# Moving GpSimd's masked queries and memsets behind the first group's work in an attention and mixture-of-experts kernel

## The chip, the cores and the metric

The kernel runs on the 8 cores of one Trainium2 chip. Each core takes one sequence of 512 tokens of width 128 and all the weights; the cores exchange nothing. The time is the device time of the slowest core in microseconds (us), the median of the runs. The engines of a core are TensorE (PE in the rows; PEld is its weight load), VectorE (DVE), ScalarE (ACT), GpSimd (POOL) and SyncE (SP), which issues the transfers. They run beside each other and wait for each other by semaphores.

## The reference

Input x is (8, 512, 128). A block of attention and a block of routed experts, each between layer norms, with residuals:

```python
# attention: 16 heads of width 8, relative positions clipped to +-127
Q, K, V = proj(Wq, bq), proj(Wk, bk), proj(Wv, bv)           # of layernorm(x)
scores = (Q @ K.T + einsum('bhid,ijd->bhij', Q, rel_emb)) / sqrt(8)
attn   = softmax(scores);  out = (attn @ V) @ Wo.T + bo
x = x + layernorm(out)

# experts: softmax gate over 32, 4 of 8 groups kept, then the 4 best experts
h = silu(xf @ w1e + b1e) * (xf @ w3e + b3e)                  # for each of 32 experts, inner width 64
y = sum_e weight_e * (h @ w2e + b2e)  +  shared expert of width 128
x = x + layernorm(y)                                         # xf = layernorm(x)
```

## The kernel before

The 512 queries are cut into 64 tiles of 8 queries; a tile holds 8 queries times 16 heads in 128 rows and all 512 keys as columns. Sixteen tiles make a group, so there are 4 groups, numbered 0 to 3. Scores of one tile (`scores(t)`, L1058 and L1063) are two products into one PSUM bank. The content part takes `qc`, queries masked by head so that one product serves four heads, against `k_stack`. The position part takes `qp`, the rows of the queries spread over 8 phases, against `toep`, the relative embeddings laid out as a Toeplitz matrix.

So before a group's scores two masked tensors have to exist:

- `qc` of the group, from `q_stack` by a multiplication with `groupmask` (SBUF to SBUF, fp16).
- TensorE turns `qc` into query rows in PSUM (`query_rows(g)`, L1029), ScalarE copies them to `q_rows` (`take_rows(g)`, L856), and `qp` of the group is `q_rows` times a column of `phase` for each of 8 phases. An instruction for one phase writes one fp16 element in every eight, that is, one every 16 bytes.

For group 0 the work is shared. VectorE makes two of the four heads of `qc` (L601) and four phases of `qp` (L609), GpSimd two heads (L449) and one phase (L456), ScalarE three phases (L869). For groups 1 to 3 GpSimd makes all of both: 4 instructions of 96x512 per group for `qc` (`content_queries`, L424), one of 128x2048 per group for `qp` (`position_queries`, L433). Ahead of these it clears `v_pad`, `zeros` and `gt` (L414 to L416), and behind them it splits the expert weights w1 and w3 into high and low fp16 parts (`split_weights`, L441 and L443). SyncE waits for the first split before it loads w3.

The order on each engine is written out by hand. The loop over t runs TensorE's steps in this order: scores of tile t, transposes of tile t - 3 (L964), then what the table `AT` puts at t, then a step of `mix_values` (L1090), the product of the probabilities of an earlier group with the values. The first mixing step stands at t = 22 and waits for the last `take_rows`. On VectorE a turn is: the negated row maximum of tile t (L625), then the move of the transposed probabilities of tile t - 4 out of PSUM (L632, odd tiles mostly; ScalarE has the even ones, L884). On ScalarE it is the exponential of tile t (L876) and its moves. TensorE has three banks for scores and three for transposes, so the transposes of tile t - 3 can't start before those of tile t - 6 are moved. From t = 24 VectorE also builds tables for later selections (`selections()`): a copy (L614), a reduction (L616) and four casts (L620), all from SBUF to SBUF. They are spread over tiles 24, 25 and 26, behind and ahead of the moves.

In `AT`, `rows` says at which t TensorE does the query rows of groups 1, 2 and 3, and `rows_out` at which t ScalarE copies them. `values` and `values_out` (17 and 18) are the projection of the values and its copy into the cleared `v_pad`.

Of the kernel before, what the change touches and what calls it, by code (L numbers as in the profile page):

```python
# [18 lines left out]
ALU = mybir.AluOpType  # L19
# [3 lines left out]
P = 128  # L23
CORES, SEQ, DIM = 8, 512, 128
HEADS, DK = 16, 8
REL, MAXLEN = 255, 128
NT = SEQ // P
QT = P // HEADS
TILES = SEQ // QT
PER = P // QT  # L30
COLG = 4
HG = HEADS // COLG
ROWS = HG * DK
PARTS = 3
STACK = PARTS * ROWS
# [26 lines left out]
LAG_Y = 4  # L62


AT = dict(rows=(None, 5, 8, 11), rows_out=(None, 6, 9, 12), late=14, late_out=15, values=17, values_out=18,
          out_bias=20, out_bias_out=21, mix=6,
          sums=33, spread=38, attn_out=47, attn=48, project=49, norms=50, normedT=56, normedT_out=56, low=57,
          logits=58, logit_max=59, gate_exp=60, gate=61)
# [7 lines left out]
EARLY = 1  # L76
ALSO_ACT = (47, 49)
WARM = (4, 1, 1, 2, 12)
QC_VEC = 2
QP_SHARE = (4, 7)  # L80
LAST_KEYS_HIGH = (0, 0, 0, 1)
LAST_KEYS_LOW = (0, 1, 3, 6)
NA13 = 4
# [25 lines left out]
def program(nc, x, Wq, bq, Wk, bk, Wv, bv, Wo, bo, rel, gw, gb, w1, b1, w3, b3, w2, b2,  # L109
            sw1, sb1, sw3, sb3, sw2, sb2, out):  # L110
    ctx = ExitStack()
    with ctx:
# [3 lines left out]
        def sem(name):  # L116
            return ctx.enter_context(nc.semaphore(name))
# [4 lines left out]
        groupmask = sb("groupmask", [P, HG])  # L122
        phase_two = sb("phase_two", [P, 2, QT])
        phase = sb("phase", [P, QT])
# [6 lines left out]
        zeros = sb("zeros", [P, EXPERTS])  # L131
        mask_tmp = sb("mask_tmp", [P, HEADS])
        rows = sb("rows", [P, 4, P])
# [27 lines left out]
        q_stack = sb("q_stack", [STACK, COLG, SEQ], F16)  # L161
        k_stack = sb("k_stack", [STACK, COLG, 3, SEQ], F16)
        qc = sb("qc", [STACK, COLG, TILES, HG, QT], F16)
        q_rows = sb("q_rows", [P, NT, PER, HEADS], F16)
        qp = sb("qp", [P, TILES, HEADS, QT], F16)
# [69 lines left out]
        s_ql = sem("queries_low")  # L235
# [7 lines left out]
        s_kept = sem("embedding_lines_stored")  # L243
        s_toep = sem("toeplitz_loaded")
        s_qc0 = sem("first_content_queries_by_vector")
        s_qc0p = sem("first_content_queries_by_gpsimd")
        s_qc = sem("content_queries")
        s_qr = sem("query_rows_in_psum")
        s_qr2 = sem("query_rows")
        s_qp0 = sem("first_position_queries_by_vector")  # L250
        s_qp0a = sem("first_position_queries_by_scalar")
        s_qp0p = sem("first_position_queries_by_gpsimd")
        s_qp = sem("position_queries")
        s_latep = sem("late_weightsT_in_psum")
        s_lateT = sem("late_weightsT")
# [120 lines left out]
        def _(pool):  # L376
            count = [0, 0]

            def mask(ins):

                count[0] += 1
                ins.then_inc(s_mask, 1)
                pool.wait_ge(s_mask, count[0])
# [27 lines left out]

            rstd(0, slice(0, NT), 1)
            mask(pool.memset(ones_row, 1.0))
            mask(pool.memset(v_pad[:, :, :], 0.0))  # L414
            mask(pool.memset(zeros[:, :], 0.0))
            mask(pool.memset(gt[:, :, :, :], 0.0))  # L416
            assert count[0] == N_MASK, count[0]

            def content_queries(g):

# [23 lines left out]
                                   op=ALU.subtract).then_inc(s_w13, 1)  # L444


            pool.wait_ge(s_ql, COLG)
            for h in range(QC_VEC, HG):
                last = pool.tensor_tensor(out=qc[:, :, 0:PER, h, :],  # L449
                                          in0=q_stack[:, :, 0:P].rearrange("p c (t i) -> p c t i", i=QT),  # L450
                                          in1=groupmask[0:STACK, h:h + 1].unsqueeze(2).unsqueeze(3)
                                          .to_broadcast([STACK, COLG, PER, QT]), op=ALU.mult)
            last.then_inc(s_qc0p, 1)
            pool.wait_ge(s_qr2, 1)
            for i in range(QP_SHARE[1], QT):
                last = pool.tensor_tensor(out=qp[:, 0:PER, :, i], in0=q_rows[:, 0, :, :],  # L456
                                          in1=phase[:, i:i + 1].unsqueeze(2).to_broadcast([P, PER, HEADS]), op=ALU.mult)
            last.then_inc(s_qp0p, 1)
            for g in range(1, NT):
                content_queries(g)  # L460
            for g in range(1, NT):
                position_queries(g)
            split_weights(0, s_w1)
            split_weights(1, s_w3)
# [22 lines left out]
        def _(dve):  # L487
# [109 lines left out]
            for c in range(COLG):  # L597
                low_queries(c)
            dve.wait_ge(s_ql, COLG)
            for h in range(QC_VEC):  # L600
                last = V.tensor_scalar(qc[:, :, 0:PER, h, :],  # L601
                                       q_stack[:, :, 0:P].rearrange("p c (t i) -> p c t i", i=QT),
                                       groupmask[0:STACK, h:h + 1], None, ALU.mult)
# [1 line left out]
            for c in range(COLG):  # L605
                first_keys(c)
            dve.wait_ge(s_qr2, 1)
            for i in range(QP_SHARE[0]):
                last = V.tensor_scalar(qp[:, 0:PER, :, i], q_rows[:, 0, :, :], phase[:, i:i + 1], None, ALU.mult)  # L609
            last.then_inc(s_qp0, 1)  # L610

# [206 lines left out]
        def _(act):  # L818
# [46 lines left out]
                first_keys(c)  # L865
            take_rows(0)
            act.wait_ge(s_qr2, 1)
            for i in range(*QP_SHARE):
                last = A.activation(qp[:, 0:PER, :, i], q_rows[:, 0, :, :], ACT.Copy, scale=phase[:, i:i + 1])  # L869
            last.then_inc(s_qp0a, 1)  # L870

# [87 lines left out]
        def _(pe):  # L959
# [52 lines left out]
            def query_rows(g):  # L1012

                bank = ROWS_B[g]
                if g == 0:
                    pe.wait_ge(s_qc0, 1)
                    pe.wait_ge(s_qc0p, 1)
                else:
                    pe.wait_ge(s_qc, g)
                if g == 1:  # L1020
                    pe.wait_ge(s_kl, 2 * COLG + 6)
                if g > 1:
                    pe.wait_ge(s_qr2, g)
                places = ROWS // DK
                for r in range(places):
                    for c in range(COLG):
                        i = QT - 1 - (c * places + r) % QT
                        to = slice(c * ROWS, (c + 1) * ROWS)
                        last = M(bank[to, 0:PER * HEADS].rearrange("p (c t h) -> p c t h", c=COLG, h=HG),  # L1029
                                 to_phase[0:STACK, i * P + c * ROWS:i * P + (c + 1) * ROWS],  # L1030
                                 qc[:, :, g * PER:(g + 1) * PER, :, i], start=(r == 0), stop=(r == places - 1))
                last.then_inc(s_qr, 1)
# [6 lines left out]
            def scores(t):  # L1039
                bank = S[t % NS]  # L1040
                if t == 0:
                    pe.wait_ge(s_toep, 32)
                    pe.wait_ge(s_kl, 2 * COLG)
                    pe.wait_ge(s_qp0, 1)
                    pe.wait_ge(s_qp0a, 1)
                    pe.wait_ge(s_qp0p, 1)
                elif t % PER == 0:
                    pe.wait_ge(s_qp, t // PER)
                if t == PER:
                    pe.wait_ge(s_kl, 4 * COLG)  # L1050
                if t >= NS:
                    pe.wait_ge(s_e, t - NS + 1)
                left, right = window(t)
                first = True
                for side, lo, hi in ((LEFT, 0, left), (MID, left, right), (RIGHT, right, SEQ)):
                    if lo < hi:
                        for c in range(COLG):
                            M(bank[c * ROWS:(c + 1) * ROWS, lo:hi], qc[:, c, t, :, :].rearrange("p h i -> p (h i)"),  # L1058
                              k_stack[:, c, side, lo:hi], start=first, stop=False)
                        first = False  # L1060
                for k in range(2):
                    at = ORIGIN - t * QT
                    last = M(bank[:, left:right], qp[:, t, :, :].rearrange("p h i -> p (h i)"),  # L1063
                             toep[:, k, at + left:at + right], start=False, stop=(k == 1))
                last.then_inc(s_s, 1)
# [189 lines left out]
```

## Time and profile before

| what | us |
|---|---|
| runs: median (lowest to highest) | 193.37 (193.34 to 193.6) |
| profiled execution, slowest core, first to last instruction | 191.6 |
| the same of the other cores | 190.2 to 191.5 |
| TensorE busy | 176.4 (92%) |
| VectorE busy | 131.2 (68%) |
| ScalarE busy | 118.0 (62%) |
| GpSimd busy | 74.3 (39%) |

The execution's own time is its span of 191.6 us and what lies around it; the median of the runs is 1.77 us above the span. Times in the rows are microseconds from the span's start. A busy TensorE is not one at its peak, since its instructions overlap, but where it is busy without a gap nothing else sets the pace. GpSimd's busy share is low over the whole span, yet it is nearly all in the first 76 us.

### The profile page before, as it was taken

How to read it: one execution, taken by the hardware profiler on the slowest of the kernel's cores; microseconds unless marked ns; L12 is line 12 of the kernel's file. 1: busy time of each engine (PE TensorE's matmuls, PEld its weight loads, DVE VectorE, ACT ScalarE, POOL GpSimd, SP SyncE). 2: the span in 40 equal slices, each digit the busy share in tenths (PEclk: the TensorE clock that was granted, in tenths of full speed). 3: DMA queues.
4: the chain of work that ended last, by engine and by line, in shares of the span. 5: the costliest groups of instructions: out<-in, count | busy, mean ns of one | idle time of the engine just before them, and what ended most of it. 6: DMA issues, size and time to landing. Idle time of an engine off the chain costs nothing.

```text
span 191.6 us, 5011 instructions; the slowest of 8 cores (190.2 to 191.6 us)
## 1 busy us (share of the span) xinstructions
PE 176.4 (92%) x1976; PEld 118.5 (62%) x1976; DVE 131.2 (68%) x317; ACT 118.0 (62%) x280; POOL 74.3 (39%) x79
## 2 busy tenths in 40 slices
PE   3799837999999999999999999999999889999990
PEld 2653332555575776666766667676777668778780
DVE  2927997976577896774667995985583895335334
ACT  3326695767676866785667996743457944446630
POOL 4701499937798039000000200001563443354531
PEclk9999995799999999999999999999999999999997
DMA  2134950000000540000000000000000000000000
GB/s 57 31 85 93 230 150 3 0 5 0 3 0 0 151 88 0 3 0 5 3 3 0 0 3 3 2 3 3 0 3 3 0 0 2 3 0 27 0 3 27
DMA packets 5437, 4.79 MB, mean 25 GB/s; under 512 B 601, under 2 KB 4894, under 8 KB 5414
## 3 DMA queue, kind: packets, MB, share of 16 engines
q1 hardware_dynamic: 5324, 4.46, 9.5%
q8 instruction: 16, 0.26, 0.5%
q14 instruction: 7, 0.06, 0.1%
q10 hardware_dynamic: 90, 0.01, 0.0%
HBM read 4.19 MB, written 0.28 MB: 23 GB/s over the span
## 4 chain that ended last, share of the span: by engine, by line
PE 79%; DVE 12%; issue 3%; ACT 2%; DMA 2%; POOL 1%; POOLq 0%; DVEq 0%; ACTq 0%
PE T L964 15%; PE S L1063 11%; PE O L1090 10%; PE S L1058 10%; PE S L1134 4%; PE O L1165 3%; PE T L1165 3%; DVE qp L609 3%; PE O L1029 3%; PE T L1148 3%; PE S L1135 3%; PE S L1136 3%; PE S L1006 2%; DVE k_stack L586 2%; DMA x_in<-in_L_attn_x 2%
## 5 line engine op out<-in xcount | busy, mean ns | idle before, releaser
L876 ACT ACTIVATE probs<-S,neg_max 128x512 f32<-128x512 f32 x64 | 44.0, 688 | 26.6 <-DVE neg_max L625 26.2
L625 DVE TENSOR_REDUCE neg_max<-S 128x1 f32<-128x512 f32 x64 | 43.7, 687 | 22.3 <-PE S L1063 21.7
L470 POOL TENSOR_TENSOR act<-act,probsT 128x256 f32<-128x256 f32 x32 | 23.2, 727 | 48.7 <-ACT probsT L924 48.7
L964 PE MATMUL T<-ident,probs 128*128 128x128 f32 x256 | 39.4, 278 | 0.0
L964 PEld LDWEIGHTS T<-ident,probs 128*128 128x128 f32 x256 | 30.6, 144 | 2.1 <-issue 0.4
L1058 PE MATMUL S<-k_stack,qc 96*32 96x160 f16 (+32 forms) x512 | 26.9, 286 | 4.0 <-DVE qp L609 4.0
L745 DVE SCALAR_TENSOR_TENSOR h_sb<-S,late_cols,act 128x256 f32<-128x256 f32 x30 | 14.3, 482 | 21.2 <-POOL act L470 17.7
L1063 PE MATMUL S<-toep,qp 128*128 128x136 f16 (+31 forms) x128 | 25.9, 286 | 0.0
L1090 PE MATMUL O<-probsT,v_pad 128*32 128x128 f32 x512 | 21.7, 280 | 0.0
L914 ACT ACTIVATE act<-S,late_cols 128x256 f32<-128x256 f32 x30 | 14.3, 475 | 10.8 <-PE S L1136 10.6
L632 DVE COPY probsT<-T 128x512 f32<-128x512 f32 x30 | 20.4, 678 | 0.4 <-PE T L964 0.4
L884 ACT ACTIVATE probsT<-T 128x512 f32<-128x512 f32 x34 | 20.1, 591 | 0.4 <-PE T L964 0.4
L409 POOL TENSOR_TENSOR stats<-stats,mhalf 128x2 f32<-128x2 f32 (+1 forms) x7 | 5.2, 742 | 38.0 <-DVE stats L514 37.9
L1058 PEld LDWEIGHTS S<-k_stack,qc 96*32 96x32 f16 x512 | 11.2, 98 | 11.9 <-issue 9.4
L924 ACT ACTIVATE probsT<-T 128x256 f32<-128x256 f32 x32 | 12.3, 385 | 9.6 <-PE T L1148 9.6
L1134 PE MATMUL S<-x_hl,w_hi 128*128 128x256 f16 x60 | 16.6, 277 | 1.1 <-DVE h_sb L745 1.1
L1135 PE MATMUL S<-x_hl,w_hi 128*128 128x256 f16 x60 | 16.4, 273 | 0.0
L1136 PE MATMUL S<-x_hl,w_lo 128*128 128x256 f16 x60 | 16.4, 273 | 0.0
L1063 PEld LDWEIGHTS S<-toep,qp 128*128 128x128 f16 x128 | 7.3, 98 | 14.5 <-issue 14.5
L1090 PEld LDWEIGHTS O<-probsT,v_pad 128*32 128x32 f32 x512 | 11.7, 109 | 6.5 <-issue 6.3
L424 POOL TENSOR_TENSOR qc<-q_stack,groupmask 96x512 f16<-96x512 f16 x12 | 14.0, 1196 | 0.0
L433 POOL TENSOR_TENSOR qp<-q_rows,phase 128x2048 f16<-128x2048 f16 x3 | 11.0, 3661 | 5.7 <-ACT q_rows L856 5.7
(184 smaller groups left out, 268.2 us busy)
## 6 DMA issues: line engine op xcount, KB each, us to landing
x_in<-in_L_attn_x SPq DMA_DIRECT2D x1, 256.0 KB, 3.1
out_dram<-xn SPq DMA_DIRECT2D x2, 128.0 KB, 1.9
toep<-embedding_lines_dram SPq DMA_DIRECT2D x2, 126.0 KB
w<-in_L_ffn_sw SPq DMA_DIRECT2D x2, 64.0 KB, 2.6
probsT<-in_L_attn_Wq SPq DMA_DIRECT2D x1, 64.0 KB, 1.9
probsT<-in_L_attn_Wk SPq DMA_DIRECT2D x1, 64.0 KB, 2.0
probsT<-in_L_attn_Wv SPq DMA_DIRECT2D x1, 64.0 KB
probsT<-in_L_attn_Wo SPq DMA_DIRECT2D x1, 64.0 KB
```

Of the source, the lines that this page charges most:

```text
L470: pool.tensor_tensor(out=act1[:, a, :], in0=act1[:, a, :], in1=c_sb[:, n % NA13, :], op=ALU.mult).then_inc(s_g, 1)
L625: V.tensor_reduce(neg_max[:, t:t + 1], S[t % NS][:, :], AX, ALU.max, negate=True).then_inc(s_m, 1)
L632: V.tensor_copy(probsT[:, g % 2, :, at:at + QT], T[t % NS][:, :].rearrange("p (n i) -> p n i", i=QT)).then_inc(s_tv, 1)
L876: A.activation(probs[:, t % NE, :], S[t % NS][:, :], ACT.Exp, bias=neg_max[:, t:t + 1], accum_out=sums[:, t:t + 1]).then_inc(s_e, 1)
L884: A.activation(probsT[:, g % 2, :, at:at + QT], T[t % NS][:, :].rearrange("p (n i) -> p n i", i=QT), ACT.Copy).then_inc(s_ta, 1)
L964: last = pe.transpose(bank[:, t * P:(t + 1) * P], src[:, t, :], ident[:, :])
L1058: M(bank[c * ROWS:(c + 1) * ROWS, lo:hi], qc[:, c, t, :, :].rearrange("p h i -> p (h i)"), k_stack[:, c, side, lo:hi], start=first, stop=F ...
L1063: last = M(bank[:, left:right], qp[:, t, :, :].rearrange("p h i -> p (h i)"), toep[:, k, at + left:at + right], start=False, stop=(k == 1))
L1090: last = M(O[c * ROWS:(c + 1) * ROWS, g * P:(g + 1) * P], v_pad[:, j * COLG + c, h * ROWS:(h + 1) * ROWS], probsT[:, g % 2, j * HEADS + c ...
L1134: M(bank, w13_hi[:, w, k, :], x2_hl[:, 0, at], start=True, stop=False)
L1135: M(bank, w13_hi[:, w, k, :], x2_hl[:, 1, at], start=False, stop=False)
L1136: last = M(bank, w13_lo[:, w, k, :], x2_hl[:, 0, at], start=False, stop=True)
```

## The change

GpSimd has no part in group 0 any more. VectorE makes all four heads of its `qc` and six phases of its `qp`, ScalarE two phases. GpSimd waits until VectorE has finished `qp` of group 0, then does both tensors of group 1, then the three memsets, then `qc` of groups 2 and 3, and `qp` of groups 2 and 3. The query rows of groups 2 and 3 move on TensorE from t = 8 and 11 to t = 15 and 20, and their copies on ScalarE from t = 9 and 12 to t = 16 and 21. The splits of the expert weights stay last.

```diff
-AT = dict(rows=(None, 5, 8, 11), rows_out=(None, 6, 9, 12), late=14, late_out=15, values=17, values_out=18,
+AT = dict(rows=(None, 5, 15, 20), rows_out=(None, 6, 16, 21), late=14, late_out=15, values=17, values_out=18,
...
-QC_VEC = 2
-QP_SHARE = (4, 7)
+QP_VEC = 6
...
             mask(pool.memset(ones_row, 1.0))
-            mask(pool.memset(v_pad[:, :, :], 0.0))
-            mask(pool.memset(zeros[:, :], 0.0))
-            mask(pool.memset(gt[:, :, :, :], 0.0))
...
-            pool.wait_ge(s_ql, COLG)
-            for h in range(QC_VEC, HG):
-                last = pool.tensor_tensor(out=qc[:, :, 0:PER, h, :], ...
-            last.then_inc(s_qc0p, 1)
-            pool.wait_ge(s_qr2, 1)
-            for i in range(QP_SHARE[1], QT):
-                last = pool.tensor_tensor(out=qp[:, 0:PER, :, i], in0=q_rows[:, 0, :, :], ...
-            last.then_inc(s_qp0p, 1)
-            for g in range(1, NT):
+            pool.wait_ge(s_qp0, 1)
+            content_queries(1)
+            position_queries(1)
+            mask(pool.memset(v_pad[:, :, :], 0.0))
+            mask(pool.memset(zeros[:, :], 0.0))
+            mask(pool.memset(gt[:, :, :, :], 0.0))
+            assert count[0] == N_MASK, count[0]
+            for g in range(2, NT):
                 content_queries(g)
-            for g in range(1, NT):
+            for g in range(2, NT):
                 position_queries(g)
             split_weights(0, s_w1)
             split_weights(1, s_w3)
...
-            for h in range(QC_VEC):
+            for h in range(HG):
                 last = V.tensor_scalar(qc[:, :, 0:PER, h, :],
...
-            for i in range(QP_SHARE[0]):
+            for i in range(QP_VEC):
                 last = V.tensor_scalar(qp[:, 0:PER, :, i], q_rows[:, 0, :, :], phase[:, i:i + 1], None, ALU.mult)
...
-            for i in range(*QP_SHARE):
+            for i in range(QP_VEC, QT):
                 last = A.activation(qp[:, 0:PER, :, i], q_rows[:, 0, :, :], ACT.Copy, scale=phase[:, i:i + 1])
...
-                    pe.wait_ge(s_qc0p, 1)
...
-                    pe.wait_ge(s_qp0p, 1)
```

On GpSimd, from the end of its early masks to the splits of the expert weights (v_pad, zeros, gt: cleared tensors; act and h belong to the experts), there stands before:

```order
L413 MEMSET rows 1x128
L414 MEMSET v_pad 128x2560 [waits masks_made]
L415 MEMSET zeros 128x32 [waits masks_made]
L416 MEMSET gt 128x512 [waits masks_made]
L449 TENSOR_TENSOR qc<-q_stack,groupmask 96x4x16x8 [waits queries_low,masks_made]
L449 TENSOR_TENSOR qc<-q_stack,groupmask 96x4x16x8
L456 TENSOR_TENSOR qp<-q_rows,phase 128x256 [waits query_rows]
L424 TENSOR_TENSOR qc<-q_stack,groupmask 96x512 [waits queries_low]
...
L433 TENSOR_TENSOR qp<-q_rows,phase 128x2048 [waits query_rows] x3
L441 CAST w_hi<-w 128x2176 [waits first_expert_weights_loaded]
L443 TENSOR_TENSOR w_lo<-w,w_hi 128x2176 [waits gpsimd_steps]
```

and at the same place now (the first line's semaphore, first_position_queries_by_vector, is the one that VectorE raises behind its last qp of group 0):

```order
L410 MEMSET rows 1x128
L417 TENSOR_TENSOR qc<-q_stack,groupmask 96x512 [waits queries_low,first_position_queries_by_vector,masks_made]
L417 TENSOR_TENSOR qc<-q_stack,groupmask 96x512 x3
L426 TENSOR_TENSOR qp<-q_rows,phase 128x2048 [waits query_rows]
L443 MEMSET v_pad 128x2560
L444 MEMSET zeros 128x32 [waits masks_made]
L445 MEMSET gt 128x512 [waits masks_made]
L417 TENSOR_TENSOR qc<-q_stack,groupmask 96x512 [waits queries_low,masks_made]
...
L426 TENSOR_TENSOR qp<-q_rows,phase 128x2048 [waits query_rows] x2
L434 CAST w_hi<-w 128x2176 [waits first_expert_weights_loaded]
L436 TENSOR_TENSOR w_lo<-w,w_hi 128x2176 [waits gpsimd_steps]
```

The memsets moved behind one group's queries, and all of it behind VectorE's qp.

On TensorE, at tile 15 (its scores end with the 128x256 line; L964 and L952 are transposes), before:

```order
L1063 MATMUL S<-toep,qp 128x256 x2
L964 MATMUL T<-ident,probs 128x128 [waits probsT_by_vector,probs_ready]
L964 MATMUL T<-ident,probs 128x128 x3
L1058 MATMUL S<-k_stack,qc 32x264 [waits probs_ready,keys_low,position_queries]
L1058 MATMUL S<-k_stack,qc 32x264 x3
```

and now:

```order
L1049 MATMUL S<-toep,qp 128x256 x2
L952 MATMUL T<-ident,probs 128x128 [waits probsT_by_vector,probs_ready]
L952 MATMUL T<-ident,probs 128x128 x3
L1016 MATMUL O<-qc,to_phase 32x256 [waits query_rows,content_queries]
L1016 MATMUL O<-qc,to_phase 32x256 x15
L1044 MATMUL S<-k_stack,qc 32x264 [waits probs_ready,keys_low,position_queries]
L1044 MATMUL S<-k_stack,qc 32x264 x3
```

The query rows of group 2, which waited for GpSimd's content queries at tile 8, now wait for them here.

## Rows read from the trace of the kernel before

**Rows 1.** The page: the span, and part 5's maximum and exponential of a tile
```profile
span 191.6 us, 5011 instructions; the slowest of 8 cores (190.2 to 191.6 us)
...
L876 ACT ACTIVATE probs<-S,neg_max 128x512 f32<-128x512 f32 x64 | 44.0, 688 | 26.6 <-DVE neg_max L625 26.2
L625 DVE TENSOR_REDUCE neg_max<-S 128x1 f32<-128x512 f32 x64 | 43.7, 687 | 22.3 <-PE S L1063 21.7
```

**Rows 2.** Busy by stretch: length, PE, PEld, DVE, ACT, POOL, granted clock, DMA
```profile
38.00:110.00 72.00, 72.00 (x1030) 47.05 (x1023) 52.86 (x101) 51.52 (x132) 25.03 (x10) 1.00 0.07 18
...
30.00:35.00 5.00, 5.00 (x54) 1.97 (x47) 4.04 (x8) 2.38 (x6) 5.00 (x6) 0.50 0.01 3
```

**Rows 3.** Timeline, content queries of group 0: start, length, engine, instruction, [idle before <-releaser]
```profile
18.52 0.35 DVE L601 TENSOR_SCALAR qc<-q_stack,groupmask 96x512 f16<-96x512 f16 x1
...
18.63 1.13 POOL L449 TENSOR_TENSOR qc<-q_stack,groupmask 96x512 f16<-96x512 f16 x1 [8.68 <-DVE q_stack L580]
...
18.78 1.13 DVE L601 TENSOR_SCALAR qc<-q_stack,groupmask 96x512 f16<-96x512 f16 x1
...
20.95 0.65 PE L1029 MATMUL S<-qc,to_phase 96*32 96x256 f16 x4 [0.54 <-POOL qc L449]
```

**Rows 4.** Timeline, position queries of group 0 beside GpSimd's of group 1
```profile
23.72 1.72 DVE L609 TENSOR_SCALAR qp<-q_rows,phase 128x256 f16<-128x256 f16 x1
...
25.55 1.63 ACT L869 ACTIVATE qp<-q_rows,phase 128x256 f16<-128x256 f16 x1
...
27.85 1.77 DVE L609 TENSOR_SCALAR qp<-q_rows,phase 128x256 f16<-128x256 f16 x1
...
29.00 1.43 POOL L424 TENSOR_TENSOR qc<-q_stack,groupmask 96x512 f16<-96x512 f16 x1
...
29.84 0.62 PE L1058 MATMUL S<-k_stack,qc 96*32 96x136 f16 x8 [3.98 <-DVE qp L609]
...
30.40 1.03 POOL L424 TENSOR_TENSOR qc<-q_stack,groupmask 96x512 f16<-96x512 f16 x1
```

**Rows 5.** Timeline of GpSimd: two of the memsets, position queries of group 1
```profile
6.85 2.24 POOL L414 MEMSET v_pad<- 128x2560 f32 x1
...
9.36 0.59 POOL L416 MEMSET gt<- 128x512 f32 x1
...
41.44 3.66 POOL L433 TENSOR_TENSOR qp<-q_rows,phase 128x2048 f16<-128x2048 f16 x1 [3.02 <-ACT q_rows L856]
```

**Rows 6.** Timeline of TensorE: scores of tiles 3, 4, 9, 16, 17, query rows of group 2
```profile
32.54 0.62 PE L1058 MATMUL S<-k_stack,qc 96*32 96x160 f16 x8
...
34.32 0.62 PE L1058 MATMUL S<-k_stack,qc 96*32 96x168 f16 x8
...
42.00 2.03 PE L1029 MATMUL O<-qc,to_phase 96*32 96x256 f16 x16
43.81 0.44 PE L1058 MATMUL S<-k_stack,qc 96*32 96x208 f16 x8
...
53.56 0.40 PE L1058 MATMUL S<-k_stack,qc 96*32 96x264 f16 x8
...
54.66 0.40 PE L1058 MATMUL S<-k_stack,qc 96*32 96x272 f16 x8
```

**Rows 7.** Timeline of GpSimd: low part of the first split, high part of the second
```profile
57.11 4.33 POOL L443 TENSOR_TENSOR w_lo<-w,w_hi 128x2176 f16<-128x2176 f32 x1
70.11 2.00 POOL L441 CAST w_hi<-w 128x2176 f16<-128x2176 f32 x1 [8.67 <-DMA w<-in_L_ffn_w]
```

**Rows 8.** Two lines of VectorE: shortest/median/longest ns, first and last start in us
```profile
L620 DVE CAST bc_sel<-eye x4: 416/418/427, 66.6 to 69.4; 128x512 f16<-128x512 f32 x4
...
L726 DVE CAST cwx<-cw_hi x2: 195/400/604, 129.9 to 157.1; 128x64 f32<-128x64 f16 x2
```

**Rows 9.** Timeline of TensorE: first mixing step (tile 22), transposes of tile 24
```profile
62.90 0.43 PE L1090 MATMUL O<-probsT,v_pad 128*32 128x128 f32 x8
...
69.61 0.60 PE L964 MATMUL T<-ident,probs 128*128 128x128 f32 x4
```

More of the change, by code:

```diff
@@ L245, in program @@
         s_qc0 = sem("first_content_queries_by_vector")
-        s_qc0p = sem("first_content_queries_by_gpsimd")
         s_qc = sem("content_queries")
@@ L251, in program @@
         s_qp0a = sem("first_position_queries_by_scalar")
-        s_qp0p = sem("first_position_queries_by_gpsimd")
         s_qp = sem("position_queries")
@@ L413, in _ @@
             mask(pool.memset(ones_row, 1.0))
-            mask(pool.memset(v_pad[:, :, :], 0.0))
-            mask(pool.memset(zeros[:, :], 0.0))
-            mask(pool.memset(gt[:, :, :, :], 0.0))
-            assert count[0] == N_MASK, count[0]
             def content_queries(g):
@@ L444, in split_weights @@
                                    op=ALU.subtract).then_inc(s_w13, 1)
-            pool.wait_ge(s_ql, COLG)
-            for h in range(QC_VEC, HG):
[L449 to L452, printed above, removed]
-            last.then_inc(s_qc0p, 1)
-            pool.wait_ge(s_qr2, 1)
-            for i in range(QP_SHARE[1], QT):
-                last = pool.tensor_tensor(out=qp[:, 0:PER, :, i], in0=q_rows[:, 0, :, :],
-                                          in1=phase[:, i:i + 1].unsqueeze(2).to_broadcast([P, PER, HEADS]), op=ALU.mult)
-            last.then_inc(s_qp0p, 1)
-            for g in range(1, NT):
+            pool.wait_ge(s_qp0, 1)
[6 more added lines that the diff above has]
+            for g in range(2, NT):
                 content_queries(g)
-            for g in range(1, NT):
+            for g in range(2, NT):
                 position_queries(g)
```

## The prediction

> **What bounds the kernel now.** I read first the busy time by stretch, then the timeline around TensorE's two early waits, then GpSimd's own line of work, then VectorE's instructions that touch only SBUF. From 38 to 110 us TensorE is busy all the time (72.00 of 72.00 us) at a granted clock of 1.00 [rows 2]: what delays TensorE there delays the end. Before that it waits twice: 0.54 us ahead of the first group's query rows, for GpSimd [rows 3], and 3.98 us ahead of the first scores, for VectorE's masked queries (qp) [rows 4].
>
> VectorE's qp instructions are slow because GpSimd runs beside them. Of two VectorE instructions of one form, the first takes 0.35 us; the second, begun 0.15 us after a GpSimd instruction, takes 1.13 and ends when that one has ended [rows 3]. Likewise a GpSimd query instruction takes 1.43 us beside a qp instruction and 1.03 alone, so a qp instruction keeps GpSimd out for 0.40; the last one ends at 27.85 + 1.77 = 29.62, that is 0.62 after the handover at 29.00 [rows 4]. So the two take turns, whole instruction by whole instruction.
>
> **The front.** VectorE now does four qc instructions instead of two, alone: 0.26 apart (18.52 to 18.78), the last 0.35 long, 18.52 + 0.78 + 0.35 = 19.65. Before, the second ended at 19.91 [rows 3], so the eight key instructions and what follows come 0.25 earlier, and VectorE reaches qp at 23.72 - 0.25 = 23.47 [rows 4]. TensorE's query rows can come forward only by their wait, 0.54, which is more than the 0.25: VectorE, which did not wait for their copy before, does not now. Six qp instructions alone: at least 0.40 apart with a tail of 0.62, 2.6 us; at most 0.62 apart, 3.7. I take 2.9 (nearer to the lower bound, since the next instruction can begin once the ports are free), giving 26.37. ScalarE's two instructions, as long as the one of 25.55 (1.63) [rows 4], and started some 0.5 before VectorE's, end before 26.2. The first scores start 0.22 after the last qp (29.84 against 29.62), now at 26.6: a gain of 3.3, between 2.4 and 3.6.
>
> The 3.98 us of idling was followed by a granted clock of 0.50 (1.2 GHz) from 30 to 35 us [rows 2]. Now the idle time is about 1.2, so I take 1.00 to stand. VectorE's maxima and key instructions fill the stretch anyway and set its length; of the faster clock only the first scores and the last tile's work count: gain 0.4, bounds 0 and 1.5.
>
> **GpSimd's later work.** It now starts after VectorE's qp. Its four content queries of group 1 (4 × 1.03) end 4.1 later, in time for tile 5, whose turn comes one tile after the 34.32 of tile 4, over 6 us behind the first scores at 29.84 [rows 4, 6]. The copy of group 1's rows releases GpSimd at what was 41.44. From there its queue is in a fixed order: position queries 3.66 [rows 5], the three memsets 3.1 (6.85 to 9.36 + 0.59) [rows 5], content queries of group 2, 4.1: done 10.85 later, at 52.3 in the old time. TensorE asks for them after tile 15, where it now does group 2's rows. In the old time that is 53.56, less two blocks of query rows that no longer stand before it (those of tiles 8 and 11), 1.81 each (42.00 to 43.81): 49.94 [rows 6]. Wait: 2.35 us, bounds 2.0 and 2.7. The sum that moves with the front cancels. The memsets themselves are early enough for their reader (the values' copy, two tiles later than this).
>
> Group 3's rows are copied by ScalarE behind tile 21's exponential, and the first mixing step needs them. Scores (some 0.75), a maximum and an exponential of 0.69 each and two short ScalarE instructions stand against two tiles of TensorE's 1.10 (53.56 to 54.66) [rows 1, 6]: 0.3 more, bounds 0 and 0.6.
>
> **What GpSimd's lateness collides with.** Behind group 3's position queries stand the two instructions that split the expert weights, 2.00 and 4.33 us [rows 7]. Before, they were over at 61.44, and VectorE's five SBUF-only copies and casts for the selection tables (the casts at 66.6 to 69.4, 0.42 each) [rows 8] met an idle GpSimd. Now count from the end of group 3's copy, R, which in the old time lies at the first mixing step, 62.90 [rows 9], since that waits for it. GpSimd runs position queries to R+3.7, the first split to about R+5.9, the second from about R+6.3 to R+10.6. VectorE reaches the first cast at 66.6 - 62.9 = R+3.7 or just behind it, and waits for the first split, to about R+6.3 with its own time; the second cast, wanted at R+6.9 behind a maximum, for the whole second split: R+10.6. Behind it in VectorE's queue stands the move of tile 21's transposed probabilities, done at R+11.6. TensorE needs it before tile 24's transposes, the instruction of 69.61 in the old time [rows 9], R+6.7. It waits 4.9 us. Bounds: 0, if GpSimd lets VectorE in within a long instruction (the longest in these rows that such a VectorE instruction sat out took 1.13), and 5.8, if nothing before absorbs it. I take 4.9: a cast from SBUF to SBUF took 0.60 instead of 0.20 us later in the kernel, where GpSimd works in short instructions [rows 8], so this kind does wait.
>
> The Trainium skill ("SBUF — State Buffer", Who interferes with whom) says that a VectorE instruction in a two-port mode and a GpSimd instruction exclude each other for the whole instruction. By that rule the wait is the 4.9 us just worked out; by the opposite reading it would be near 0. The trace agrees for instructions of 1.03 us (1.43 beside a qp instruction) and is silent for 4.33 [rows 4, 7].
>
> After 4.9 us of idling I expect half the clock again, as after the 3.98: some 6 us of it [rows 2]. There one tile's scores and transposes take 1.78 (32.54 to 34.32) against 1.10 [rows 6], so 6 us do the work of 3.7: loss 2.3, bounds 0 and 3. The wait of 2.35 at tile 15 is shorter than either; I take it to leave the clock as it is.
>
> The next load of weights waits for the second split, then takes 8.67 before its own two splits [rows 7]: R+19.3 to R+25.7. VectorE's product of the reciprocals for tile 33, both inputs in SBUF, falls at about R+24.5: 0.2, bounds 0 and 3.
>
> Everything else is hidden: the later position queries are wanted at tiles 32 and 48, both weight splits before tile 66, and their ends move by some 12 us into a stretch where GpSimd was idle.
>
> **Sum.** - 3.3 - 0.4 + 2.35 + 0.3 + 4.9 + 2.3 + 0.2 = + 6.35 us, on a span of 191.6 [rows 1]: 197.95. The median of the runs is 193.37, 1.77 above the span; with the same around it, 199.7. The bounds of the terms leave about 197 to 202 if the collision is real.
>
> **Rivals.**
> 1. GpSimd gives way within a long instruction. Then the table casts cost VectorE a microsecond or less, the idling and its clock go, and - 3.3 - 0.4 + 2.35 + 0.3 = - 1.05 remains: 192.3. This ends on the other side. It decides if a cast beside the 4.33 us split is over in about 1 us or less. For it: no row shows so long a block. Against it: every block that is shown lasts to the end of GpSimd's instruction.
> 2. The block is there, but TensorE idles less or its clock does not fall: + 4.0, about 197.4. For it: I counted VectorE's wait whole, and TensorE's next instructions may be let through earlier by ScalarE's share of the moves. Against it: the tile 24 transposes need this very move.
> 3. The qp instructions are slow by themselves, because each element goes to another place 16 bytes on. ScalarE's take 1.63 in the same pattern without sharing anything with GpSimd [rows 4]. Then the pace is 1.39 apart: 23.47 + 5 × 1.39 + 1.77 = 32.2, the first scores at 32.4, 5.9 later than forecast: 205.6. Against it: GpSimd's 1.43 against 1.03 [rows 4] is explained only by turns of 0.40. The Trainium skill ("Advanced Engine Details and Errata", SBUF Cachelines) has it that accesses that each go to another 16-byte line pay a penalty. By that rule the strided writes cost something on every engine, and the 0.62 tail may be that.
> 4. The whole effect is nil, the front's gain against the wait at tile 15 with a small block of VectorE: 193 to 193.7. It needs rival 1's yielding with the front at its lower bound.
>
> **Chances.** Forecast 0.58; rival 1 0.17; rival 2 0.13; rival 3 0.06; rival 4 0.06. The time is the forecast's, 199.7; its own range is 197 to 202. With rivals 2 and part of 1 the range is 192.5 to 202. A difference of 0.2% (0.4 us) is what a measurement of this kernel can tell from none. Faster: rival 1, 0.17. Within: rival 4, 0.06. Slower: 0.58 + 0.13 + 0.06 = 0.77.
>
> **What the profile will show.** The qp instructions near 0.4 to 0.6 us apart and the first scores near 26.6; 1.39 apart would be rival 3. A wait of TensorE of about 2.35 us for GpSimd's content queries at the second block of query rows; none, or one under 1, would make that step wrong. One cast of the selection tables over 3.5 us long beside the 4.33 us split, and TensorE idle for some 4.9 us ahead of a block of transposes, with a clock of 0.50 after it. If the casts stay below 1.5 us, the forecast is wrong and the time is near 192.

## The result, and the profile after

The changed kernel takes 199.18 us (median of 4 runs, 198.16 to 199.31), the kernel before 193.47 beside it. The ratio is 1.028 (95% interval 1.0265 to 1.030): slower by 2.8%. The forecast was 199.7 us, slower. In some executions the cores of one die ran at a lower clock and took some per cent longer; every time and ratio here and in the experiments is of the others alone.

The page of the kernel after, its span and the groups that answer to rows 1:

```profile
span 197.5 us, 5011 instructions; the slowest of 8 cores (194.5 to 197.5 us)
...
L864 ACT ACTIVATE probs<-S,neg_max 128x512 f32<-128x512 f32 x64 | 44.0, 688 | 37.8 <-DVE neg_max L613 37.6
L613 DVE TENSOR_REDUCE neg_max<-S 128x1 f32<-128x512 f32 x64 | 43.6, 687 | 27.7 <-PE S L1049 27.2
```

The work of a tile costs what it did, 0.69 us each. What grew is the time in which both engines wait, 26.6 to 37.8 and 22.3 to 27.7 us [rows 1]. The waits of TensorE from 18 to 100 us (total, times, longest) say who began it:

```profile
PE T L952 <- DVE probsT L620: 4.1, 1, 4.1
PE S L1044 <- DVE qp L597: 2.1, 1, 2.1
PE O L1016 <- POOL qc L417: 2.0, 1, 2.0
PE O L1076 <- ACT q_rows L844: 0.4, 1, 0.4
```

The second line is what is left of the 3.98 us of before [rows 4]; the other three are new. The busy time by stretch, with columns as in rows 2:

```profile
25.00:31.00 6.00, 6.00 (x58) 2.83 (x51) 5.81 (x11) 4.18 (x11) 3.10 (x4) 0.50 0.01 3
...
47.00:53.00 6.00, 6.00 (x52) 3.41 (x45) 1.82 (x3) 1.46 (x4) 5.06 (x5) 0.72 0.01 3
...
73.00:81.00 8.00, 8.00 (x91) 5.09 (x92) 4.66 (x8) 4.32 (x11) 0.13 (x1) 0.62 0.64 141
```

The seventh number is the granted clock: behind each of the three longer waits it is well under 1. The first of them had its like before (0.50 from 30 to 35 us), the other two had not: there it was 1.00 all the way from 38 to 110 us [rows 2]. A full 8.00 of 8.00 us busy hides this, since slow instructions count as busy.

VectorE and GpSimd around tile 24, from their timelines:

```profile
65.67 1.81 DVE L608 CAST bc_sel<-eye 128x512 f16<-128x512 f32 x1
67.40 0.68 DVE L613 TENSOR_REDUCE neg_max<-S 128x1 f32<-128x512 f32 x1
68.00 3.92 DVE L608 CAST bc_sel<-eye 128x512 f16<-128x512 f32 x1
71.85 0.68 DVE L620 COPY probsT<-T 128x512 f32<-128x512 f32 x1
...
65.20 2.00 POOL L434 CAST w_hi<-w 128x2176 f16<-128x2176 f32 x1
67.28 4.37 POOL L436 TENSOR_TENSOR w_lo<-w,w_hi 128x2176 f16<-128x2176 f32 x1
```

This is the collision as it was forecast. The first cast ends (at 67.48) when the 2.00 us split is over, the second (71.92) when the 4.37 us one is; alone each took 0.42 [rows 8]. The maximum between them reads PSUM and is not held up (0.68). Behind the second stands the move of the transposed probabilities, which TensorE waits for.

Where the time went, from the starts of TensorE's instructions in the slowest core of each kernel (core 1 before, core 2 after; the cores differ by some tenths):

| stretch | change, us | forecast |
|---|---|---|
| start to the first scores (29.84 to 24.19) | -5.65 | -3.3 |
| tiles 0 to 5 (half the clock here in both) | +0.3 | -0.4 |
| wait at tile 15 | +2.3 | +2.35 |
| half the clock behind it | +1.35 | 0 |
| ahead of the first mixing step | +0.46 | +0.3 |
| wait at tile 24 | +4.30 | +4.9 |
| half the clock behind it | +2.87 | +2.3 |
| the rest, with the second split | 0 | +0.2 |
| sum | +5.9 | +6.35 |

### The profile page after: what moved, and what is told of

It reads as the page before. It is cut to its first block, busy times and chain, and to the rows that moved or that the text cites. A ratio compares the mean times of both kernels' runs of the same rounds, so it can differ in the third digit from the quotient of the medians.

```text
span 197.5 us, 5011 instructions; the slowest of 8 cores (194.5 to 197.5 us)
## 1 busy us (share of the span) xinstructions
PE 179.7 (91%) x1976; PEld 120.6 (61%) x1976; DVE 133.5 (68%) x321; ACT 116.5 (59%) x279; POOL 69.3 (35%) x76
## 4 chain that ended last, share of the span: by engine, by line
PE 71%; DVE 11%; POOL 6%; issue 4%; ACT 3%; SPq 2%; DMA 1%; POOLq 0%; DVEq 0%; ACTq 0%
PE T L952 13%; PE S L1049 9%; PE O L1076 9%; PE S L1044 8%; PE S L1120 4%; PE O L1151 3%; PE T L1151 3%; PE O L1016 3%; PE T L1134 3%; DVE bc_sel L608 3%; PE S L1122 3%; PE S L1121 3%; POOL qc L417 2%; DVE k_stack L574 2%; POOL qp L426 2%
## 5 line engine op out<-in xcount | busy, mean ns | idle before, releaser
L864 ACT ACTIVATE probs<-S,neg_max 128x512 f32<-128x512 f32 x64 | 44.0, 688 | 37.8 <-DVE neg_max L613 37.6
L613 DVE TENSOR_REDUCE neg_max<-S 128x1 f32<-128x512 f32 x64 | 43.6, 687 | 27.7 <-PE S L1049 27.2
L952 PE MATMUL T<-ident,probs 128*128 128x128 f32 x256 | 41.6, 288 | 4.2 <-DVE probsT L620 4.1
L952 PEld LDWEIGHTS T<-ident,probs 128*128 128x128 f32 x256 | 32.3, 150 | 7.2 <-issue 5.3
L1044 PE MATMUL S<-k_stack,qc 96*32 96x160 f16 (+32 forms) x512 | 27.9, 294 | 2.1 <-DVE qp L597 2.1
L1049 PE MATMUL S<-toep,qp 128*128 128x136 f16 (+31 forms) x128 | 27.2, 297 | 0.0
L1076 PE MATMUL O<-probsT,v_pad 128*32 128x128 f32 x512 | 22.2, 284 | 0.4 <-ACT q_rows L844 0.4
L417 POOL TENSOR_TENSOR qc<-q_stack,groupmask 96x512 f16<-96x512 f16 x12 | 12.1, 1038 | 17.4 <-DVE qp L597 17.3
L1044 PEld LDWEIGHTS S<-k_stack,qc 96*32 96x32 f16 x512 | 11.3, 99 | 9.9 <-issue 7.8
```

The source lines that it names most:

```text
L613: V.tensor_reduce(neg_max[:, t:t + 1], S[t % NS][:, :], AX, ALU.max, negate=True).then_inc(s_m, 1)
L864: A.activation(probs[:, t % NE, :], S[t % NS][:, :], ACT.Exp, bias=neg_max[:, t:t + 1], accum_out=sums[:, t:t + 1]).then_inc(s_e, 1)
L952: last = pe.transpose(bank[:, t * P:(t + 1) * P], src[:, t, :], ident[:, :])
L1076: last = M(O[c * ROWS:(c + 1) * ROWS, g * P:(g + 1) * P], v_pad[:, j * COLG + c, h * ROWS:(h + 1) * ROWS], probsT[:, g % 2, j * HEADS + c ...
```

## The experiments

Each edit is against the kernel after, unless another is named. A ratio is to the kernel before, with its 95% interval.

### 1. The tables five tiles later

```diff
-            parts = [(24, selections()), ...
+            parts = [(29, selections()), ...
```

> The changed kernel with VectorE's selection tables built from tile 29 instead of tile 24, when the weight split of 4.3 us is over. If the loss at tile 24 is VectorE's casts waiting for that split by turns, the 4.1 us of idling and the half clock behind it go: 199.2 - 4.3 - 2.9 = 192.0 us. If the idling comes from the late splits or the late third copy of query rows in another way, 199 stays.

192.03 us, ratio 0.993 (0.991 to 0.995). VectorE's casts on its timeline:

```profile
74.22 0.42 DVE L608 CAST bc_sel<-eye 128x512 f16<-128x512 f32 x1
75.15 0.75 DVE L608 CAST bc_sel<-eye 128x512 f16<-128x512 f32 x2
76.42 0.41 DVE L608 CAST bc_sel<-eye 128x512 f16<-128x512 f32 x1
```

The casts cost nothing as soon as GpSimd is idle, TensorE's wait at tile 24 is gone, and the 7.2 us that the table puts down to it and its clock come back. Without the collision the change would have been a small gain, so the collision decides the sign.

### 2. The low parts in pieces

The subtraction of both splits runs as four instructions of 4, 4, 4 and 5 blocks.

```diff
-                pool.tensor_tensor(out=w13_lo[:, n, :, :], in0=w13[:, :, :], in1=w13_hi[:, n, :, :], ...
+                for k in (0, 4, 8, 12):
+                    to = slice(k, NB if k == 12 else k + 4)
+                    last = pool.tensor_tensor(out=w13_lo[:, n, to, :], in0=w13[:, to, :], ...
```

> The changed kernel with the low part of each weight split in four instructions of about 1.1 us instead of one of 4.3. If a turn is one instruction long, each cast waits at most 1.1 us, TensorE idles for some 1.5 us at tile 24 and its clock stays: about 193.5 us. If GpSimd keeps the ports as long as instructions stand in its queue, the second cast still takes 3.9 us and the time stays at 199.

193.67 us, ratio 1.001 (0.998 to 1.004). The casts (timeline of VectorE), GpSimd beside them, and TensorE's wait at tile 24:

```profile
66.86 1.81 DVE L611 CAST bc_sel<-eye 128x512 f16<-128x512 f32 x1
69.20 0.78 DVE L611 CAST bc_sel<-eye 128x512 f16<-128x512 f32 x1
70.50 0.78 DVE L611 CAST bc_sel<-eye 128x512 f16<-128x512 f32 x1
71.79 0.78 DVE L611 CAST bc_sel<-eye 128x512 f16<-128x512 f32 x1
...
68.47 5.35 POOL L438 TENSOR_TENSOR w_lo<-w,w_hi 128x512 f16<-128x512 f32 x4
...
PE T L955 <- DVE probsT L623: 1.0, 1, 1.0
```

The same work beside the same casts, in shorter instructions, saves 5.5 us: a cast waits for the end of the instruction that runs, not for GpSimd's whole work. GpSimd pays for it (5.35 against 4.37 us), and TensorE has no wait for that. The first cast still meets the whole 2.00 us high part.

### 3. Only the memsets moved

Against the kernel before: the three memsets stand between the content and the position queries, and nothing else changes.

> The kernel before, with only the three memsets moved behind GpSimd's content queries, into the 3.0 us in which it was idle. If the memset of v_pad made VectorE's four normalisations of x take 3.3 us instead of 1.1 by the same turns, TensorE's first projection comes 1.75 us earlier and up to 1.4 more is won at its clock there: 190.3 to 191.7 us. If the earlier start seen in the changed kernel is scatter between executions, 193.5 stays.

190.32 us, ratio 0.984 (0.980 to 0.988). The normalisation of the tokens on VectorE's timeline, in the kernel before:

```profile
6.72 3.31 DVE L564 TENSOR_SCALAR xn<-x_in,stats 128x128 f32<-128x128 f32 x4
```

and in this one, with TensorE's longest wait:

```profile
6.83 1.11 DVE L564 TENSOR_SCALAR xn<-x_in,stats 128x128 f32<-128x128 f32 x4 [0.16 <-POOL stats L409]
...
PE S L1058 <- DVE qp L609: 4.0, 1, 4.0
```

Before, the memset of v_pad ran beside these four instructions, from 6.85 to 9.09 us [rows 5], and they took 2.2 us longer. It only writes. This is a part of the gain that the prediction did not have. The 4.0 us wait for qp stays, as it must.

A second part hangs on it. In the kernel before TensorE idles 1.14 us for xn, and its first products behind that take about twice as long as in this run, where they take 1.10 and 1.02 us:

```profile
11.24 2.02 PE L1006 MATMUL S<-xnT,probsT 128*96 128x512 f32 x2
13.06 1.91 PE L1006 MATMUL T<-xnT,probsT 128*96 128x512 f32 x2
```

From the start of the first to that of the last of these products there pass 8.15 us on the slowest core before (6.59 to 8.15 over its eight cores), and 6.08 or 6.09 on every core here, with GpSimd's work on the content queries where it was. It is the loss of clock that the expectation has as "up to 1.4". The granted clock shows it on core 7 of the kernel before (0.50 from 12 to 14 us), on the others it reads 1.00 there, so the lengths are the evidence.

### 4. Only the share of group 0 moved

Against the kernel before: GpSimd has no part in group 0, and waits for VectorE's qp; its queue is otherwise as before, memsets first.

> The kernel before with only group 0's share taken from GpSimd (VectorE four heads and six phases, GpSimd waits for them, then works as before; memsets and query rows in their old places). With the qp instructions 0.6 apart instead of 1.4 the first scores come 2.5 us earlier: 191.0 us. If VectorE's larger share eats the gain, 193.5 or more.

191.46 us, ratio 0.989 (0.986 to 0.992). Timeline of VectorE and TensorE's waits:

```profile
6.82 3.23 DVE L550 TENSOR_SCALAR xn<-x_in,stats 128x128 f32<-128x128 f32 x4 [0.16 <-POOL stats L406]
...
23.59 3.67 DVE L595 TENSOR_SCALAR qp<-q_rows,phase 128x256 f16<-128x256 f16 x6
...
PE S L1042 <- DVE qp L595: 2.2, 1, 2.2
PE Y L984 <- DVE xn L550: 1.5, 1, 1.5
```

Runs 3 and 4 split the front's gain: the memsets free xn (3.31 to 1.11 us) and the pace of the products behind it, 3.1 us in all; the share frees qp (the wait goes from 4.0 to 2.2), 2.0 us. Ahead of qp the share changes next to nothing: the first qp starts at 23.59 us here and at 23.72 before [rows 4]. Each makes the kernel faster by itself.

### 5. Content queries first

GpSimd makes the content queries of groups 1 to 3 ahead of its first position queries and the memsets. The query rows stay at tiles 15 and 20.

```diff
-            content_queries(1)
+            for g in range(1, NT):
+                content_queries(g)
             position_queries(1)
             ...memsets...
-            for g in range(2, NT):
-                content_queries(g)
```

> The changed kernel with GpSimd's content queries of groups 2 and 3 directly behind those of group 1, ahead of its position queries and the memsets, in the 8 us in which it waits for the first copied rows. If the wait at tile 15 is only the queue order, the 2.0 us of idling and the 1.35 us of half clock behind it go, the collision at tile 24 stays: 199.2 - 3.6 = 195.6 us. If the rows' late place in TensorE's order costs by itself, 198 or more.

196.32 us, ratio 1.015 (1.010 to 1.020). TensorE's longer waits:

```profile
PE T L951 <- DVE probsT L619: 4.1, 1, 4.1
PE S L1043 <- DVE qp L596: 2.2, 1, 2.2
```

The wait at tile 15 is gone, 2.9 us of the 3.65 that it and its clock cost came back, and the collision at tile 24 stayed: it hangs on when group 3's rows are copied, not on when its content queries are done.

### 6. And the query rows early again

Run 5 with the `AT` of the kernel before: `rows` at 5, 8, 11, `rows_out` at 6, 9, 12.

> As the one before, and the query rows and their copies of groups 2 and 3 back at tiles 8, 11 and 9, 12. The weight split is then over some 4 us before the tables. The front's gain is all that is left: 193.5 - 5.4 = 188.1 us. If the front's gain seen in the two traces is partly scatter, 190 or more.

188.65 us, ratio 0.975 (0.971 to 0.978), faster than both. On GpSimd's timeline the splits are back where nobody meets them, and the cast of the tables runs alone:

```profile
51.73 1.99 POOL L434 CAST w_hi<-w 128x2176 f16<-128x2176 f32 x1
53.80 4.33 POOL L436 TENSOR_TENSOR w_lo<-w,w_hi 128x2176 f16<-128x2176 f32 x1
...
62.96 0.43 DVE L607 CAST bc_sel<-eye 128x512 f16<-128x512 f32 x1
```

The front's gain is kept whole, and none of the three later losses is left. The 10.5 us against the kernel after are the +11.3 of the table's rows behind tile 5, to within a microsecond.

### 7. Products in the wait at tile 15

Eight products of 128x128 into an unused part of the bank keep TensorE busy during the wait.

```diff
+                if g == 2:
+                    for _ in range(8):
+                        M(O[:, 3 * P:], ident[:, :], ident[:, :], start=True, stop=True)
```

> The changed kernel with 8 products of a 128x128 matrix in the wait at tile 15, into a part of a bank that nobody reads then: TensorE is busy for 1.96 of the 2.0 us. If the idling is what lowers the clock, the 1.35 us lost at half clock behind it come back: 197.8 us. If the clock falls for another reason, 199.2, and its trace shows 0.50 behind tile 15 again.

199.33 us, ratio 1.027 (1.023 to 1.031): no gain, where 1.4 was expected. Yet where it acts it did what it should. Slowest core (3), by stretch:

```profile
47.00:53.00 6.00, 5.84 (x66) 3.45 (x65) 1.99 (x4) 2.32 (x6) 5.49 (x6) 1.00 0.00 0
82.00:88.00 6.00, 4.96 (x72) 3.35 (x70) 5.69 (x5) 1.64 (x5) 5.15 (x2) 1.00 0.01 3
88.00:94.00 6.00, 5.02 (x46) 2.96 (x46) 3.80 (x7) 4.54 (x12) 0.00 (x0) 0.72 0.01 3
```

The clock behind tile 15 is 1.00, and from group 2's rows to the first mixing step it takes 13.44 us instead of 14.78. But from 82 to 88 us VectorE is nearly always busy, TensorE is not, and then the clock falls to 0.72, where after had 1.00. The timelines of VectorE and GpSimd and TensorE's wait there show why:

```profile
82.90 4.33 POOL L436 TENSOR_TENSOR w_lo<-w,w_hi 128x2176 f16<-128x2176 f32 x1
...
83.72 3.79 DVE L629 TENSOR_TENSOR recip_q<-recip,eye 128x256 f32<-128x256 f32 x1
...
PE S L1047 <- ACT probs L864: 2.0, 1, 2.0
```

VectorE's product of the reciprocals, 0.41 us alone, now falls inside the second split. In the kernel after it started at 86.00 on the slowest core, late enough to lose only 1.15 us, with no wait of TensorE behind it; but on its core 7, which is nearly 3 us ahead there (83.12), it took 3.44, and TensorE waited 1.7. So it looks as if the gain was there and the second split took it back. This is an explanation after the fact; run 9 tests it.

### 8. More products ahead of the first scores

```diff
-WARM = (4, 1, 1, 2, 12)
+WARM = (4, 1, 1, 2, 20)
```

> The changed kernel with 20 instead of 12 products ahead of the first scores, so that TensorE is busy until they start. If the idling of 2.1 us lowers the clock, it stays at 1.00 over tiles 0 to 4; VectorE fills that stretch, so 0.4 us are won: 198.8. If TensorE set its length, 1.5 or more: 197.7.

198.52 us (198.32 to 198.65), ratio 1.025 (1.023 to 1.027). The stretch that had 0.50 in the kernel after, and TensorE's waits in it:

```profile
25.00:31.00 6.00, 4.21 (x63) 2.35 (x62) 5.74 (x11) 4.08 (x11) 3.31 (x4) 1.00 0.33 91
...
PE S L1044 <- ACT probs L864: 1.8, 3, 0.7
```

With the full clock TensorE is busy for 4.21 us instead of 6.00 and spends the rest waiting for the probabilities: VectorE (5.74 of 6.00) sets the length. The median is 0.66 below that of the kernel after, and the ranges of the two overlap; the lengths on the cores are clearer. From the first scores to the query rows behind tile 5 there pass 6.75 or 6.76 us on all eight cores here. In the kernel after it is 7.52 to 7.61 on the five cores at half clock and 6.75 on the three at full clock. So half the clock there costs about 0.8 us, not the 1.79 of busy time. On the slowest core here a part went again: its product of the reciprocals met the second split (2.57 us), and TensorE waited 0.8 for that.

### 9. Run 7 with the second split in pieces

The first split stays whole, so that the collision at tile 24 stays.

```diff
+                parts = [(0, NB)] if n == 0 else [(0, 4), (4, 8), (8, 12), (12, NB)]
+                for lo, hi in parts:
+                    last = pool.tensor_tensor(out=w13_lo[:, n, lo:hi, :], in0=w13[:, lo:hi, :], ...
```

> The kernel after with the eight products at tile 15, and the low part of the second weight split alone in four instructions instead of one (the first split stays whole, so the block at tile 24 stays). Theory: with the products the loop came 1.34 us earlier, but then VectorE's product of the reciprocals met the second split's 4.33 us instruction (3.79 us long on the slowest core, against 0.41 in the kernel before), TensorE idled 2.0 us for the probabilities and ran at a lower clock after it. Cut in four, the second split blocks VectorE for about 1.1 us at most: the reciprocals' product takes at most 1.6 us on every core, no TensorE wait for the probabilities over 0.7 us near 85 us, and the 1.34 us show in the time: 197.9 (197.4 to 198.4). Rival: the products' gain was lost for another reason (the clock falls there by itself, or the cores scatter): then 199.2 as before.

198.03 us (197.28 to 198.43), ratio 1.022 (1.018 to 1.025), 1.3 us below run 7. The product of the reciprocals takes 0.44 to 1.65 us over the eight cores (1.36 to 3.79 in run 7), and TensorE waits for no probabilities there. The slowest core:

```profile
84.08 0.88 DVE L632 TENSOR_TENSOR recip_q<-recip,eye 128x256 f32<-128x256 f32 x1
```

The two intervals overlap by a little, but the lengths on every core say the same as the time: the second split had taken run 7's gain. What the run can't tell is how much of the 1.3 the kernel after alone would gain from the same pieces, since its slower cores miss the split.

### 10. Group 0's position queries written side by side

It leaves out the right order of group 0's position queries; each instruction writes as many elements, next to each other instead of one every 16 bytes. ScalarE's two instructions are changed in the same way.

```diff
-                last = V.tensor_scalar(qp[:, 0:PER, :, i], q_rows[:, 0, :, :], phase[:, i:i + 1], ...
+                last = V.tensor_scalar(qp[:, 2 * i:2 * i + 2, :, :].rearrange("p t h i -> p (t h i)"), ...
```

> The kernel after, with position queries of group 0 written side by side by VectorE and ScalarE instead of one element every 16 bytes (same count of elements; it leaves out the right order of group 0's position queries). Theory: the step of 0.60 us from one of VectorE's instructions to the next is the scattered write; packed they come 0.25 to 0.35 apart and ScalarE's take about 0.4 instead of 1.15; the first scores come some 1.5 us earlier, near 22.6 instead of 24.2, and the time is 197.7. Rival: the 0.60 is the fixed cost of an instruction on 256 elements read from PSUM rows or of its handover; then 0.55 to 0.60 apart again, first scores at 24.2 and 199.2. The blocks behind stay, since they hang on GpSimd, which starts after VectorE's position queries in both.

196.35 us, ratio 1.014 (1.010 to 1.017). The two groups on the timeline of the kernel after:

```profile
19.65 2.59 ACT L857 ACTIVATE qp<-q_rows,phase 128x256 f16<-128x256 f16 x2
20.28 3.65 DVE L597 TENSOR_SCALAR qp<-q_rows,phase 128x256 f16<-128x256 f16 x6
```

and of this one:

```profile
20.69 0.91 ACT L858 ACTIVATE qp<-q_rows,phase 128x256 f16<-128x256 f16 x2
21.29 1.27 DVE L597 TENSOR_SCALAR qp<-q_rows,phase 128x256 f16<-128x256 f16 x6
```

Six take 1.27 instead of 3.65 us, 0.2 apart instead of 0.6. The theory had the direction, but priced the scattered write too low: 2.8 us came back, not 1.5. From VectorE's first qp to the first scores there pass 1.74 instead of 3.91 us, so 2.2 are the writes; the rest is about the 0.8 of run 8, since TensorE no longer waits for qp and its clock stays at 1.00 (22 to 32 us). The run shows what the scattered pattern costs, not what in it costs it.

### 11. Run 6 with the products of run 8

> The kernel with all content queries of GpSimd before its position queries and memsets and the query rows back at tiles 5, 8 and 11 (188.65 measured), with 20 instead of 12 idle products of TensorE ahead of the first scores. The clock stays at 1.00 over tiles 0 to 4; in the kernel after the same change gave 0.65 us. Expected 188.0 if it gives the same here; 188.6 if VectorE's and ScalarE's work per tile sets the length of that stretch.

187.81 us (median of 6, 187.03 to 188.61), ratio 0.969 (0.966 to 0.972). It is 0.8 below run 6, and the two intervals overlap. The lengths agree with run 8: from the first scores to the query rows behind tile 5 there pass 6.74 to 6.76 us on all eight cores, where four cores of run 6 take 7.52 to 7.61. It is the fastest of all, 5.9 us below the kernel before (193.76 beside it) and 11.4 below the changed one.

## Why the prediction was right, and where it was not

**The collision (forecast +4.9, measured +4.30)** decided the sign, and runs 1 and 2 show it from two sides: move the casts away, or shorten what they wait for. It happened in the predicted order, with one cast behind each split. The size was 0.6 too large, since I gave GpSimd 0.6 us between its instructions that it does not take: the second split ended 10.06 us after it could start on group 3's position queries (61.59 to 71.65), not 10.6. The kernel before had already held a longer block than the 1.13 us that the prediction counted as the longest: on its core 7 the last cast of the tables took 2.08 us beside the 2.00 us of the second split's high part. The prediction read the slowest core alone. Rival 1 (GpSimd gives way) is refuted by a cast of 3.92 us, rival 2 by the idle time of 4.14 and the clock behind it.

**The half clock after it (+2.3, measured +2.87)** held as a mechanism.

**The wait at tile 15 (+2.35, measured +2.3)** held; the 10.85 us of GpSimd's queue were 10.7 (from 36.11 to the end of group 2's content queries at 46.84). But the step "I take it to leave the clock as it is" failed. After an idle time of 1.95 us TensorE ran at 1.2 GHz for much of 47 to 53 us, and that cost 1.35 us; run 7 shows it by its absence.

**The same step failed at the front.** I took 1.2 us of idling and a clock of 1.00. TensorE idled 2.12 us, and on five of the eight cores the clock was 0.50 from 25 to 31 us; so +0.3 instead of -0.4. Run 8 prices this clock at about 0.8.

**The front (-3.3, measured -5.65)** was mis-sized in one term and missed two:
- The first missed one: I read rows 5 as the length of GpSimd's queue and not for what runs beside it. The memset of v_pad held VectorE's normalisation for 2.2 us, which delayed the first projection by 1.75 us. Run 3 shows it. The prediction said that "VectorE's qp instructions are slow because GpSimd runs beside them", and did not put the same question to the rest of VectorE's early work. The Trainium skill ("SBUF — State Buffer", Who interferes with whom) says that a VectorE instruction in a two-port mode and a GpSimd instruction shut each other out for the whole instruction, and it names tensor_scalar among those that have such a mode. By that rule a write-only memset blocks too, as the 3.31 against 1.12 us here have it.
- The second missed one hangs on the first. TensorE idled 1.14 us for xn, and the products behind it ran at half pace for a while; the prediction had no term for that. From the first to the last of the projections' products it is 6.72 us on the slowest core of the kernel after, 8.15 before: 1.4 us. Run 3, which leaves GpSimd's content queries in their place, has 6.08, and run 4, which takes them away and keeps the memsets, 8.27. So this too belongs to the memset, and nothing of it to the content queries.
- VectorE's six qp took 3.65 us, the upper bound of the estimate, not 2.9. The value was chosen because "the next instruction can begin once the ports are free"; run 10 shows what holds them 0.6 apart, the scattered write. Rival 3 was thus right that the pattern is slow by itself and wrong about the size (0.6 and not 1.39). What lies between 0.60 and 1.39 was GpSimd, as run 4 shows.

**The second split (+0.2)** cost nothing on the slowest core, as the table has it, but its upper bound of 3 was the right warning: it cost 1.7 us of waiting on core 7 of the kernel after, and 2.0 on the slowest core of run 7.

So the way it went was foreseen, but that the total came so close was luck: two misses cancelled. The front gained 2.35 us more than forecast, and the clock behind the two shorter waits cost 2 us more (1.35 at tile 15, and 0.7 at the front between the -0.4 forecast and the +0.3 measured).

## What to carry to other kernels

Ask of every long GpSimd instruction, a memset too, what VectorE does from SBUF to SBUF beside it; the price is the rest of that instruction, and cutting it in pieces takes most of that away, shifting either side by a few tiles all of it. When a helper's work is put off, follow its queue to the end, for the first victim here was not what waited for the moved work but casts that met the last two instructions behind it. A gain made early shifts everything else against the transfers and the helper, so look at each core for what it now meets.

## What was not expected of the hardware

- A GpSimd memset, which reads nothing, held four VectorE instructions of SBUF operands: 3.31 us beside it, 1.11 and 1.12 without.
- The granted clock fell to 0.50 after TensorE had idled for about 2 us, not only after 3.98. It did not do so everywhere: from 25 to 31 us, after the same 2.1 us, five cores had 0.50 and three (4, 6 and 7) 1.00; behind tile 15, after 1.94 or 1.95 us, seven fell and core 3 stayed at 1.00. What tells these apart stays open.
- Even 1.14 us of idling for xn was followed by products at half pace, 2.02 and 1.91 us against 1.10 and 1.02 in run 3.
- An fp16 result written one element every 16 bytes took VectorE 0.6 us for 256 elements a row and ScalarE 1.3; side by side it took 0.2 and 0.45.
